# K and Q rows built from SBUF to SBUF, not through DRAM, in a cross-attention kernel with a mixture-of-experts layer

## The chip, the cores and the metric

One core of one Trainium2 chip. The time is device microseconds of one execution, the median of the runs shown. Profiled times are microseconds from the first instruction of one profiled execution.

## The reference

x is (32, 100, 256), the context (32, 361, 256). The first half is attention with 16 heads of 16 dimensions, the second a feed-forward layer with eight routed experts and a shared one:

```
x = x + tanh(g_xattn) * attention(layernorm(x), ctx, ctx)
    Q = ln(x) Wq + bq,  K = ctx Wk + bk,  V = ctx Wv + bv     (16 heads of 16)
    out = softmax(Q K^T / 4) V,  then Wo, bo
x = x + tanh(g_ffn) * moe(layernorm(x))
```

The change lies in the first half alone, between the projections of K and Q and the score matmuls.

## The kernel before

Each of the 32 batches passes five stages, one per step of a software pipeline (`phase1`): in one step, batch n+3 is projected (`bl`), n+2 is loaded into rows (`bv`), n+1 gets its row maxima (`bm`), n its scores, exponentials and product with V (`be`), and n-1 its output (`bf`). The steps in the middle are a hardware loop of three steps a turn; the first and last are written out. Every engine has its own order of a step's pieces, fixed by 16 places in it (`K_AT`, `Q_AT`, ...).

K and Q are each split into three bf16 parts whose sum is the float32 value: ScalarE evicts `kf` and part 0 (lines 572 and 573), VectorE and GpSimd form the rest (lines 741, 477, 491 for K; 494 to 497 for Q). `kp` holds K's parts as [128 rows, 3 parts, 2 halves of the 256 columns, 361 keys], a buffer for each of three batches, and `qp` Q's with 100 queries. Scores are one bf16 matmul over 6 x 16 = 96 rows, six pairs of parts:

```
K_PARTS = (0, 1, 2, 0, 1, 0)
Q_PARTS = (0, 0, 0, 1, 1, 2)
```

So `ks` has to hold, for each of 96 rows (pair of parts, dimension), all 16 heads of 361 keys, and `qs` all heads of 100 queries: the 256 columns that lie over 128 rows and two halves become 16 rows. That turn goes through DRAM. At the end of the step in which a batch is projected, SP writes `kp` to `kscr` (line 381, 541.5 KB) and `qp` to `qscr` (line 383, 150 KB). Early in the next step it reads `ks` back in three transfers of 48, 32 and 16 rows (line 369, 541.5, 361 and 180.5 KB) and `qs` in six of 16 rows (line 372, 50 KB each). The weight columns are laid out on the host with the dimension outside and the head inside (`by_dim`), so that a dimension's heads lie one after the other in DRAM.

Two more rows of `qs`, 96 and 97, hold the negated row maximum in two bf16 pieces, so that the score matmul of the next stage (line 972, 98 rows) subtracts it. TensorE computes the row scores (line 914), VectorE reduces them (717), TensorE transposes the maxima (1017, once a step, at its end), VectorE writes `mrow` (761, 763), and SP copies the two pieces into `qs` (390) as the last thing of its step. Line 972 of the next step waits for them (`m_in`), line 914 waits for `ks_in` and `qs_in`.

All DMAs are issued by SP, on one hardware queue and in program order. Its step is: context and x of batch n+4 (lines 341, 345), the loads of `ks` and `qs`, the x rows for the residual (378), the writes of `kscr`, `qscr` and of x2 (386), and the two `mrow` rows. At the second projected batch the context load stands after the loads of `ks` and `qs`; at step 1 the feed-forward weights (line 335, 3 MB) come before everything else. The second half reads x2 back and runs the feed-forward layer from about 546 us.

Of the kernel before, what the change touches and what calls it, by code (L numbers as in the profile page):

```python
# [31 lines left out]
B, SQ, SK, E = 32, 100, 361, 256  # L32
SKP = SK + 1
H, D = 16, 16
CI = E // 128
TOK = B * SQ
NE, HID, SHARED = 8, 128, 512
# [3 lines left out]
ROUTED_SCALE = 2.5  # L41
K_PARTS = (0, 1, 2, 0, 1, 0)
Q_PARTS = (0, 0, 0, 1, 1, 2)
ROWS = 6 * D
MROWS = ROWS + 2
KT = 128
# [71 lines left out]


def build(nc, x, ctx_t, g_x, g_f, wq, bq, wk, bk, wv, bv, wo, bo, gate_t, gate_b, up_t, down_t, sup_t, sdown_t, out):  # L120
    kscr = nc.dram_tensor("kscr", [B, 3, E, SK], BF16, kind="Internal").ap()
    qscr = nc.dram_tensor("qscr", [B, 3, E, SQ], BF16, kind="Internal").ap()
    x2scr = nc.dram_tensor("x2scr", [TOK, E], F32, kind="Internal").ap()

    with ExitStack() as ctx:
# [3 lines left out]
        def sem(name):  # L129
            return ctx.enter_context(nc.semaphore(name))  # L130
# [93 lines left out]
        rstd_ready, xn_ready = sem("rstd_ready"), sem("xn_ready")  # L224
        xnt_mm, xnt_ready = sem("xnt_mm"), sem("xnt_ready")
        q_mm, q_ready, q_chain, qp_ready = sem("q_mm"), sem("q_ready"), sem("q_chain"), sem("qp_ready")
        qscr_out = [sem(f"qscr_out{i}") for i in range(3)]

        ctx_in, ctx_hi_ready, ctx_ready = sem("ctx_in"), sem("ctx_hi_ready"), sem("ctx_ready")
        wkv_hi_ready, wkv_lo_ready = sem("wkv_hi_ready"), sem("wkv_lo_ready")  # L230
# [1 line left out]
        qs_in = [sem(f"qs_in{i}") for i in range(3)]  # L232
        ks_in = [sem(f"ks_in{i}") for i in range(3)]
        m_in = [sem(f"m_in{i}") for i in range(3)]
        kscr_out = [sem(f"kscr_out{i}") for i in range(3)]
        x2_out = [sem(f"x2_out{i}") for i in range(3)]
        k_mm, k_ready, kr_ready, k_chain, kp_ready = (
            sem("k_mm"), sem("k_ready"), sem("kr_ready"), sem("k_chain"), sem("kp_ready"))
# [78 lines left out]
        def _(sp):  # L317
# [39 lines left out]
            def step(bl, bv, bm, be, bf):  # L357
                second = bl is not None and static(bl.n) and bl.n == 1
                if bl is not None and not at_end(bl) and not second:
                    load_ahead(bl + 1)  # L360
                if bl is not None and at_start(bl):
                    load_rest()
                if bv is not None:

                    wait(sp, score_mm, UNITS * (bv.n - 2))
                    sp.wait_ge(kscr_out[bv.buf], (bv.round + 1) * 16)
                    kv = kscr[bv.n].rearrange("r (d h) k -> (r d) (h k)", h=H)
                    for lo, n in ((0, 3), (3, 2), (5, 1)):
                        sp.dma_start(ks[bv.buf][lo * D:(lo + n) * D, 0:H * SK], kv[0:n * D]).then_inc(ks_in[bv.buf], 16)
                    sp.wait_ge(qscr_out[bv.buf], (bv.round + 1) * 16)  # L370
                    for r in range(6):
                        sp.dma_start(qs[r * D:(r + 1) * D, bv.buf].rearrange("p h q -> p (h q)"),
                                     qscr[bv.n, Q_PARTS[r]].rearrange("(d h) q -> d (h q)", h=H)).then_inc(qs_in[bv.buf], 16)
                if second:
                    load_ahead(bl + 1)
                if bm is not None:
                    wait(sp, xb_ready, bm.n - 2)
                    sp.dma_start(xr[:, bm.buf], x[bass.ds(bm.n * SQ, SQ), :]).then_inc(xr_in[bm.buf], 16)
                if bl is not None:
                    sp.wait_ge(kp_ready, bl.n + 1)  # L380
                    sp.dma_start(kscr[bl.n].rearrange("r (a p) k -> p r a k", p=128), kp[:, bl.buf]).then_inc(kscr_out[bl.buf], 16)
                    sp.wait_ge(qp_ready, bl.n + 1)
                    sp.dma_start(qscr[bl.n].rearrange("r (a p) q -> p r a q", p=128), qp[:, bl.buf]).then_inc(qscr_out[bl.buf], 16)
                if bf is not None:
                    sp.wait_ge(x2_ready, bf.n + 1)
                    sp.dma_start(x2scr[bass.ds(bf.n * SQ, SQ), :], x2[:, bf.buf]).then_inc(x2_out[bf.buf], 16)
                if bm is not None:
                    for r, done in ((0, mhi_ready), (1, mrow_ready)):
                        sp.wait_ge(done, bm.n + 1)
                        sp.dma_start(qs[ROWS + r:ROWS + r + 1, bm.buf], mrow[:, r, :]).then_inc(m_in[bm.buf], 16)  # L390

# [146 lines left out]
        def _(act):  # L538
# [38 lines left out]
            def step(bl, bv, bm, be, bf):  # L577
                for i in range(H):
                    if not (bl or bv or bm or be) and i in FIRST_SLOTS:
                        slot((0, 0, 0), (1, 1, 0), FIRST_SLOTS[i])  # L580
                    if be is not None and SCORES_AT <= i < SCORES_AT + UNITS:
                        exp_unit(be, i - SCORES_AT)
                    if bl is not None and i == K_AT:
                        wait(act, kp_ready, bl.n)
                        wait(act, kscr_out[bl.buf], bl.round * 16)
                        for half in range(2):
                            act.wait_ge(k_mm, 2 * bl.n + half + 1)
                            split_first(kf[:, half], kp[:, bl.buf, 0, half], psum[:, K_BANK[half], 0:SK],
                                        bk_s[:, half:half + 1], k_ready)
                    if bv is not None and i in V_AT:  # L590
                        evict_v(bv, V_AT.index(i))
                    if bl is not None and i == X_AT:
                        act.wait_ge(xnt_mm, bl.n + 1)
                        wait(act, q_mm, bl.n)
                        nc.scalar.activation(xnt[:], psum[:, D2, 0:CI * SQ].rearrange("p (c q) -> p c q", c=CI),
                                             ACT.Copy).then_inc(xnt_ready, 1)
                    if bf is not None and i == ATT_AT:
                        act.wait_ge(att_t_mm, bf.n + 1)
                        wait(act, o_mm, bf.n)
                        nc.scalar.activation(att_t[:], psum[:, D1, 0:CI * SQ].rearrange("p (c q) -> p c q", c=CI),  # L600
                                             ACT.Copy).then_inc(att_t_ready, 1)
                    if bl is not None and i == Q_AT:
                        act.wait_ge(q_mm, bl.n + 1)
                        if at_start(bl):
                            act.wait_ge(weights_in, N_WEIGHTS)
                        wait(act, qp_ready, bl.n)
                        wait(act, qscr_out[bl.buf], bl.round * 16)
                        for half in range(2):
                            split_first(qf[:, half], qp[:, bl.buf, 0, half], psum[:, D2, half * SQ:(half + 1) * SQ],
                                        bq_s[:, half:half + 1], q_ready if half else None)  # L610
                    if bl is not None and i == (K_AT + 1 if at_start(bl) else SPLIT_AT) and not at_end(bl):
                        context_hi(bl + 1)
                    if be is not None and static(be.n) and be.n == B - 2 and i >= 4 and i % 2 == 0:
                        weights_hi_part(i // 2 - 2)
                    if be is not None and at_end(be) and i in (4, 6):
                        weights_hi_part(i // 2 + 4)
                    if be is not None and at_end(be) and i == FIRST_LN_AT:
                        for t in range(tiles_of(0)):
                            ln(0, 0, 0, t)
                if be is not None:  # L620
                    act.wait_ge(pv_mm, UNITS * (be.n + 1))
                    wait(act, pvt_mm, be.n)
                    nc.scalar.activation(pvt[:], psum[:, PV_BANK, 0:HPU * SQ], ACT.Copy).then_inc(pvt_ready, 1)
                if bv is not None:
                    evict_v(bv, len(V_AT))

            def weights_hi_part(n):

                if n == 0:

                    for i in range(3):
                        act.wait_ge(kscr_out[i], 16 * len(range(i, B, 3)))
                    act.wait_ge(kp_ready, B)
                    act.wait_ge(v_mm, NT * B)
                    act.wait_ge(ffn_weights_in, N_FFN)
                (w, hi, _), at = WEIGHTS[n // 4], slice(n % 4 * PART, (n % 4 + 1) * PART)
                nc.scalar.activation(hi[:, at], w[:, at], ACT.Copy).then_inc(weights_hi, 1)
# [267 lines left out]
        def _(pe):  # L905
            mm = nc.tensor.matmul

            def row_scores(b, h):

                wait(pe, max_ready, H * b.n + h - 1)  # L910
                if h == 0:
                    pe.wait_ge(qs_in[b.buf], (b.round + 1) * (6 * 16))
                    pe.wait_ge(ks_in[b.buf], (b.round + 1) * (3 * 16))
                mm(psum[0:SQ, ROW_BANK[h % 2], 0:SK], qs[0:ROWS, b.buf, h], ks[b.buf][0:ROWS, h * SK:(h + 1) * SK],  # L914
                   start=True, stop=True).then_inc(row_mm, 1)

# [259 lines left out]
```

## Time and profile before

| | |
|---|---|
| median of 3 runs | 799.83 us (798.16 to 800.46) |
| the profiled execution | 800.56 us, its span 798.8 us |
| TensorE busy (matmul) | 716.8 us, 90% |
| VectorE, ScalarE, GpSimd busy | 539.7, 512.4, 405.3 us |
| mean granted TensorE clock | 0.965 |
| moved by DMA | 101.48 MB, HBM read 71.39, written 29.21 |

The span is 1.8 us shorter than the profiled execution's time, which also holds what lies around it. Busy TensorE counts pipelined matmuls whose ends are modelled. Of the 40 equal slices (20 us each) of the span, the first 27 or so are the attention half.

### The profile page before, as it was taken

The numbers are of one execution on the slowest core, as the hardware profiler recorded it, in microseconds if no ns is written. First come the engines' busy times: TensorE is split into PE (matmuls) and PEld (weight loads), VectorE is DVE, ScalarE is ACT, GpSimd is POOL, SyncE is SP. The second block draws the span as 40 slices with busy tenths as digits, with TensorE's granted clock in tenths as the row PEclk, the third lists the DMA queues.
The fourth block names the chain that finished last, engine by engine and source line by source line (L and its number), as shares of the span: only waits on it lengthen the run. The fifth ranks groups of instructions, "written<-read, shape, count | busy, mean of one in ns | idle before, by whom it ended". The sixth has DMA issues, their size and how long they took to land.

```text
span 798.8 us, 24678 instructions
## 1 busy us (share of the span) xinstructions
PE 716.8 (90%) x8306; PEld 636.7 (80%) x8306; DVE 539.7 (68%) x1351; ACT 512.4 (64%) x1185; POOL 405.3 (51%) x451
## 2 busy tenths in 40 slices
PE   3688799899999999989899999767989999999997
PEld 2677688788888888878788888556979898989996
DVE  2376466677777776767677777575595868677675
ACT  3355476677777776767677777374656656565663
POOL 7445364555555564546456555133454545464543
PEclk9889699999999999999999999978999999999999
DMA  5889988898898989898899898500011010101000
GB/s 149 180 176 255 185 177 163 184 188 188 197 190 177 194 185 184 191 178 182 168 189 193 175 200 182 111 7 27 6 40 37 11 54 2 53 0 53 0 27 26
DMA packets 93617, 101.48 MB, mean 127 GB/s; under 512 B 35384, under 2 KB 86912, under 8 KB 90496
## 3 DMA queue, kind: packets, MB, share of 16 engines
q1 hardware_dynamic: 93572, 100.89, 59.0%
q8 instruction: 27, 0.44, 0.2%
q14 instruction: 18, 0.15, 0.1%
HBM read 71.39 MB, written 29.21 MB: 126 GB/s over the span
## 4 chain that ended last, share of the span: by engine, by line
PE 62%; DMA 14%; DVE 13%; issue 4%; SPq 3%; POOL 2%; ACT 1%; DVEq 0%; POOLq 0%; ACTq 0%
DMA qs<-mrow 11%; PE psum L972 9%; PE psum L985 9%; PE psum L914 8%; PE psum L1097 8%; PE psum L1083 7%; PE psum L961 4%; PE psum L929 4%; PE psum L1009 3%; PE psum L947 3%; DVE probs L873 2%; PE psum L995 2%; SPq L390 2%; DMA qs<-qscr 1%; DMA ctx_raw<-in_ctx_t 1%
## 5 line engine op out<-in xcount | busy, mean ns | idle before, releaser
L717 DVE TENSOR_REDUCE negmax<-psum 100x1 f32<-100x361 f32 x512 | 252.8, 526 | 96.2 <-PE psum L914 92.7
L560 ACT ACTIVATE probs<-psum 128x400 f32<-128x400 f32 x384 | 176.7, 507 | 52.2 <-PE psum L972 50.1
L914 PE MATMUL psum<-ks,qs 96*100 96x361 bf16 x512 | 155.9, 325 | 9.0 <-DMA qs<-qscr 6.0
L972 PE MATMUL psum<-qs,ks 98*128 98x100 bf16 x1536 | 134.9, 211 | 31.1 <-DMA qs<-mrow 25.5
L515 POOL TENSOR_TENSOR sq_lo<-sq,sq_hi 128x512 fp32r<-128x512 f32 (+2 forms) x84 | 99.0, 1179 | 110.5 <-ACT sq_hi L666 110.5
L972 PEld LDWEIGHTS psum<-qs,ks 98*128 98x128 bf16 x1536 | 102.1, 100 | 60.6 <-issue 29.3
L873 DVE SCALAR_TENSOR_TENSOR probs<-psum,cw,probs 128x256 f32<-128x256 f32 x200 | 83.5, 477 | 55.9 <-PE psum L1097 55.2
L661 ACT ACTIVATE probs<-psum 128x512 f32<-128x512 f32 (+2 forms) x84 | 46.4, 553 | 72.8 <-PE psum L1083 72.7
L1097 PE MATMUL psum<-down_hi,sq_hi 128*128 128x256 f32 x300 | 85.9, 286 | 6.5 <-DVE probs L873 2.7
L985 PE MATMUL psum<-probs,vs 128*32 128x100 f32 (+1 forms) x3072 | 82.7, 255 | 5.1 <-ACT probs L560 5.1
L1097 PE MATMUL psum<-down_hi,sq_lo 128*128 128x256 f32 x300 | 85.5, 285 | 0.0
L1097 PE MATMUL psum<-down_lo,sq_hi 128*128 128x256 f32 x300 | 85.3, 284 | 0.0
L985 PEld LDWEIGHTS psum<-probs,vs 128*32 128x32 f32 (+1 forms) x3072 | 67.1, 111 | 15.3 <-ACT probs L560 6.0
L914 PEld LDWEIGHTS psum<-ks,qs 96*100 96x100 bf16 x512 | 64.9, 128 | 13.9 <-DVE negmax L717 5.3
L477 POOL TENSOR_TENSOR kp<-kf,kp 128x722 bf16<-128x722 f32 x32 | 50.3, 1571 | 49.1 <-ACT kp L573 49.1
L572 ACT ACTIVATE kf<-psum,bk_s 128x361 f32<-128x361 f32 x64 | 36.1, 564 | 48.9 <-PE psum L929 48.9
L1097 PEld LDWEIGHTS psum<-down_hi,sq_hi 128*128 128x128 f32 x300 | 57.7, 192 | 11.8 <-issue 4.1
L961 PE MATMUL psum<-wv_hi,ctx_hi 128*128 128x256 f32 (+1 forms) x192 | 65.8, 343 | 1.2 <-issue 1.2
L487 POOL TENSOR_TENSOR att<-att,bv_s 100x256 f32<-100x256 f32 x32 | 27.4, 855 | 75.6 <-DVE att L736 75.6
L491 POOL TENSOR_TENSOR kp<-kr,kp 128x722 bf16<-128x722 f32 x32 | 47.9, 1498 | 32.7 <-DVE kr L741 32.4
L929 PE MATMUL psum<-ctx_hi,wk_hi 128*128 128x362 f32 x128 | 49.7, 388 | 14.1 <-POOL ctx_lo L466 7.7
L1097 PEld LDWEIGHTS psum<-down_lo,sq_hi 128*128 128x128 f32 x300 | 57.7, 192 | 2.4
(129 smaller groups left out, 1712.8 us busy)
## 6 DMA issues: line engine op xcount, KB each, us to landing
kscr<-kp SPq DMA_DIRECT2D x32, 541.5 KB, 6.2
ks<-kscr SPq DMA_DIRECT2D x32, 541.5 KB, 7.1
ctx_raw<-in_ctx_t SPq DMA_DIRECT2D x32, 361.0 KB, 4.6
ks<-kscr SPq DMA_DIRECT2D x32, 361.0 KB, 8.1
qs<-qscr SPq DMA_DIRECT2D x192, 50.0 KB, 7.4
ks<-kscr SPq DMA_DIRECT2D x32, 180.5 KB, 9.3
qscr<-qp SPq DMA_DIRECT2D x32, 150.0 KB, 5.5
xl<-in_x SPq DMA_DIRECT2D x32, 100.0 KB
```

The lines of the kernel that those rows point to most:

```text
L477: nc.gpsimd.tensor_tensor(kp[:, b, 1], kf[:], kp[:, b, 0], ALU.subtract).then_inc(k_chain, 1)
L515: nc.gpsimd.tensor_tensor(sq_lo[:, j % 3, 0:n], sq[:, j % 2, 0:n], sq_hi[:, j % 3, 0:n], ALU.subtract).then_inc(lo_ready, 1)
L560: nc.scalar.activation(probs[0:KT, i], psum[0:KT, SCORE_BANK[i % 2], 0:HPU * SQ], ACT.Exp, scale=SCALE).then_inc(exp_ready, 1)
L717: nc.vector.tensor_reduce(negmax[:, h:h + 1], psum[0:SQ, ROW_BANK[h % 2], 0:SK], axis=AX_X, op=ALU.max, negate=True).then_inc(max_ready, 1)
L873: ins = nc.vector.scalar_tensor_tensor(out=y[:, p, t], in0=psum[:, bank + t // 2, (t % 2) * E:(t % 2 + 1) * E], scalar=cw[:, p, t, i - 1:i ...
L914: mm(psum[0:SQ, ROW_BANK[h % 2], 0:SK], qs[0:ROWS, b.buf, h], ks[b.buf][0:ROWS, h * SK:(h + 1) * SK], start=True, stop=True).then_inc(row_ ...
L929: ins = mm(psum[:, K_BANK[half], 0:SKP], w, v, start=(i == 0), stop=(i == len(parts) - 1))
L961: ins = mm(psum[0:keys(t), D1, 0:E], v, w, start=(i == 0), stop=(i == len(parts) - 1))
L972: ins = mm(psum[0:KT, SCORE_BANK[u % 2], j * SQ:(j + 1) * SQ], ks[b.buf][0:MROWS, h * SK + t * KT:h * SK + (t + 1) * KT], qs[0:MROWS, b.bu ...
L985: ins = mm(psum[j * DV:(j + 1) * DV, PV_BANK, c * SQ:(c + 1) * SQ], vs[0:n, b.buf, t, c * HPU + j], probs[0:n, u, j * SQ:(j + 1) * SQ], st ...
L1083: ins = mm(psum[:, UP_BANK[j % 2], 0:n], w, v, start=(i == 0), stop=(i == len(parts) - 1))
L1097: ins = mm(psum[:, DOWN_BANK[(p + i) % 2] + t // 2, (t % 2) * E:(t % 2 + 1) * E], v[:, j % 3, at], w[:, j], start=(first and t % 2 == 0 an ...
```

## The change

`kscr` and `qscr` are gone. SP copies the parts of `kp` straight into the first 48 rows of `ks` (three parts, two halves, six transfers from 128 rows into 16), and those of `qp` into the three places of `qs` at which a part first occurs (`Q_AT_ROWS`), six transfers too. When these have landed (`kd_in`, `qd_in`), two copies within `ks` and three within `qs` fill the repeated rows. All of this stands in the step after the projection, where the loads stood. The wait for `score_mm` ahead of the loads is dropped, and ScalarE's waits before it overwrites `kp` and `qp` are for `kd_in` and `qd_in`. The weight columns are laid out by half, dimension and head within the half, so that 16 rows of `ks` are filled from 128 rows in order.

```
+HH = H // 2
+Q_AT_ROWS = (0, 3, 5)
...
-                    wait(sp, score_mm, UNITS * (bv.n - 2))
-                    sp.wait_ge(kscr_out[bv.buf], (bv.round + 1) * 16)
-                    kv = kscr[bv.n].rearrange("r (d h) k -> (r d) (h k)", h=H)
-                    for lo, n in ((0, 3), (3, 2), (5, 1)):
-                        sp.dma_start(ks[bv.buf][lo * D:(lo + n) * D, 0:H * SK], kv[0:n * D]).then_inc(ks_in[bv.buf], 16)
-                    sp.wait_ge(qscr_out[bv.buf], (bv.round + 1) * 16)
-                    for r in range(6):
-                        sp.dma_start(qs[r * D:(r + 1) * D, bv.buf].rearrange("p h q -> p (h q)"),
-                                     qscr[bv.n, Q_PARTS[r]].rearrange("(d h) q -> d (h q)", h=H)).then_inc(qs_in[bv.buf], 16)
+                    sp.wait_ge(kp_ready, bv.n + 1)
+                    for r in range(3):
+                        for half in range(2):
+                            sp.dma_start(ks[bv.buf][r * D:(r + 1) * D, half * HH * SK:(half + 1) * HH * SK],
+                                         kp[:, bv.buf, r, half]).then_inc(kd_in[bv.buf], 16)
+                    sp.wait_ge(qp_ready, bv.n + 1)
+                    for r, at in enumerate(Q_AT_ROWS):
+                        for half in range(2):
+                            sp.dma_start(qs[at * D:(at + 1) * D, bv.buf, half * HH:(half + 1) * HH].rearrange("p h q -> p (h q)"),
+                                         qp[:, bv.buf, r, half]).then_inc(qd_in[bv.buf], 16)
+                    sp.wait_ge(kd_in[bv.buf], (bv.round + 1) * (6 * 16))
+                    for at, n in ((3, 2), (5, 1)):
+                        sp.dma_start(ks[bv.buf][at * D:(at + n) * D, 0:H * SK],
+                                     ks[bv.buf][0:n * D, 0:H * SK]).then_inc(ks_in[bv.buf], 16)
+                    sp.wait_ge(qd_in[bv.buf], (bv.round + 1) * (6 * 16))
+                    for at, src in ((1, 0), (2, 0), (4, 3)):
+                        sp.dma_start(qs[at * D:(at + 1) * D, bv.buf].rearrange("p h q -> p (h q)"),
+                                     qs[src * D:(src + 1) * D, bv.buf].rearrange("p h q -> p (h q)")).then_inc(qs_in[bv.buf], 16)
...
-                if bl is not None:
-                    sp.wait_ge(kp_ready, bl.n + 1)
-                    sp.dma_start(kscr[bl.n].rearrange("r (a p) k -> p r a k", p=128), kp[:, bl.buf]).then_inc(kscr_out[bl.buf], 16)
-                    sp.wait_ge(qp_ready, bl.n + 1)
-                    sp.dma_start(qscr[bl.n].rearrange("r (a p) q -> p r a q", p=128), qp[:, bl.buf]).then_inc(qscr_out[bl.buf], 16)
...
-                        wait(act, kscr_out[bl.buf], bl.round * 16)
+                        wait(act, kd_in[bl.buf], bl.round * (6 * 16))
...
-                        wait(act, qscr_out[bl.buf], bl.round * 16)
+                        wait(act, qd_in[bl.buf], bl.round * (6 * 16))
...
-                    pe.wait_ge(qs_in[b.buf], (b.round + 1) * (6 * 16))
-                    pe.wait_ge(ks_in[b.buf], (b.round + 1) * (3 * 16))
+                    pe.wait_ge(qs_in[b.buf], (b.round + 1) * (3 * 16))
+                    pe.wait_ge(ks_in[b.buf], (b.round + 1) * (2 * 16))
...
-        return w.reshape(w.shape[:-1] + (H, D)).swapaxes(-1, -2).reshape(w.shape)
+        return w.reshape(w.shape[:-1] + (2, HH, D)).swapaxes(-1, -2).reshape(w.shape)
```

## Rows read from the trace of the kernel before

**Rows 1.** The page, DMA share in 40 slices; the chain that ended last, by line
```profile
DMA  5889988898898989898899898500011010101000
...
DMA qs<-mrow 11%; PE psum L972 9%; PE psum L985 9%; PE psum L914 8%; PE psum L1097 8%; PE psum L1083 7%; PE psum L961 4%; PE psum L929 4%; PE psum L1009 3%; PE psum L947 3%; DVE probs L873 2%; PE psum L995 2%; SPq L390 2%; DMA qs<-qscr 1%; DMA ctx_raw<-in_ctx_t 1%
```

**Rows 2.** Windows table: busy us of each engine, instructions, granted clock, DMA share, GB/s
```profile
103.90:498.50 394.60, 370.33 (x5493) 329.06 (x5488) 282.47 (x676) 285.01 (x701) 216.78 (x260) 1.00 0.90 184
285.94:300.00 14.06, 14.06 (x216) 12.62 (x213) 10.85 (x26) 10.93 (x27) 8.31 (x11) 1.00 0.85 167
300.00:316.14 16.14, 14.29 (x216) 12.54 (x213) 10.86 (x26) 10.97 (x27) 8.48 (x11) 1.00 0.99 192
```

**Rows 3.** Tile mrow, 103.9 to 498.5 us
```profile
L761 DVE CAST mrow<-psum x26: 249/250/250, 104.2 to 484.5; 16x100 bf16<-16x100 f32 x26
...
DMA to landing us min/median/max: 1.7/3.6/5.9
```

**Rows 4.** Waits of TensorE, 103.9 to 498.5 us: total, times, longest
```profile
PE psum L972 <- DMA qs<-mrow: 20.4, 19, 2.6
```

**Rows 5.** Timeline of TensorE, 299 to 307 us: start, length, instruction
```profile
299.99 0.25 PE L1017 MATMUL psum<-ident,negmax 100*16 100x100 f32 x1
...
301.15 0.48 PE L914 MATMUL psum<-ks,qs 96*100 96x361 bf16 x2 [0.19 <-issue]
...
306.27 0.34 PE L972 MATMUL psum<-qs,ks 98*128 98x100 bf16 x4 [1.66 <-DMA qs<-mrow]
```

**Rows 6.** Chain of waits, 285 to 332 us: start, length, what
```profile
286.00 0.18 PE psum L1017
...
290.25 0.20 PE psum L972 x4
```

**Rows 7.** Timeline of SP's queue, one step
```profile
300.65 1.17 SPq L390 DMA_DIRECT2D qs<-mrow  x2
302.09 0.40 SPq L341 DMA_DIRECT2D ctx_raw<-in_ctx_t  x1
302.68 0.33 SPq L345 DMA_DIRECT2D xl<-in_x  x1
303.80 1.26 SPq L369 DMA_DIRECT2D ks<-kscr  x3
305.58 2.83 SPq L372 DMA_DIRECT2D qs<-qscr  x6
308.61 0.29 SPq L378 DMA_DIRECT2D xr<-in_x  x1
313.11 0.42 SPq L381 DMA_DIRECT2D kscr<-kp  x1
314.80 0.41 SPq L383 DMA_DIRECT2D qscr<-qp  x1
315.40 0.41 SPq L386 DMA_DIRECT2D x2scr<-x  x1
```

**Rows 8.** Tile mrow, 286 to 288 us
```profile
DMA to landing us min/median/max: 2.4/2.5/2.6
```

**Rows 9.** Tile mrow, 515 to 546 us
```profile
DMA to landing us min/median/max: 1.6/1.7/1.7
```

**Rows 10.** Windows table, four more: kscr write, weights, ks loads, mostly qs loads
```profile
16.40:18.10 1.70, 0.00 (x0) 0.00 (x0) 1.14 (x4) 0.00 (x0) 1.62 (x3) 1.00 0.95 313
67.00:75.00 8.00, 7.52 (x125) 6.73 (x124) 6.08 (x14) 6.46 (x18) 4.91 (x5) 1.00 0.96 331
307.40:311.40 4.00, 4.00 (x50) 3.75 (x47) 3.82 (x9) 3.14 (x10) 0.75 (x2) 1.00 1.00 154
313.00:314.00 1.00, 1.00 (x10) 0.85 (x9) 0.82 (x2) 0.98 (x3) 0.99 (x2) 1.00 0.91 156
```

**Rows 11.** Chain of waits, 0 to 110 us
```profile
25.17 6.77 DMA ctx_raw<-in_ctx_t
...
76.56 11.51 DMA qs<-qscr
```

More of the change, by code:

```diff
@@ L120, in build @@
 def build(nc, x, ctx_t, g_x, g_f, wq, bq, wk, bk, wv, bv, wo, bo, gate_t, gate_b, up_t, down_t, sup_t, sdown_t, out):
-    kscr = nc.dram_tensor("kscr", [B, 3, E, SK], BF16, kind="Internal").ap()
-    qscr = nc.dram_tensor("qscr", [B, 3, E, SQ], BF16, kind="Internal").ap()
     x2scr = nc.dram_tensor("x2scr", [TOK, E], F32, kind="Internal").ap()
@@ L226, in build @@
         q_mm, q_ready, q_chain, qp_ready = sem("q_mm"), sem("q_ready"), sem("q_chain"), sem("qp_ready")
-        qscr_out = [sem(f"qscr_out{i}") for i in range(3)]
+        qd_in = [sem(f"qd_in{i}") for i in range(3)]
         ctx_in, ctx_hi_ready, ctx_ready = sem("ctx_in"), sem("ctx_hi_ready"), sem("ctx_ready")
@@ L234, in build @@
         m_in = [sem(f"m_in{i}") for i in range(3)]
-        kscr_out = [sem(f"kscr_out{i}") for i in range(3)]
+        kd_in = [sem(f"kd_in{i}") for i in range(3)]
         x2_out = [sem(f"x2_out{i}") for i in range(3)]
@@ L631, in weights_hi_part @@
                     for i in range(3):
-                        act.wait_ge(kscr_out[i], 16 * len(range(i, B, 3)))
+                        act.wait_ge(kd_in[i], 6 * 16 * len(range(i, B, 3)))
                     act.wait_ge(kp_ready, B)
```

## The prediction

> **What bounds the kernel now.** First the forty slices and the chain that ended last: in the attention part (the first 25 slices, 500 us) the DMA engines are eight to nine tenths busy, and the largest single link of the chain is the DMA qs<-mrow, 11% [rows 1]. Second, a table of windows, one long and two of a single step, from one L1017 to the next; a batch costs one such step. The first single step takes 14.06 us and TensorE is busy for all of it; the second does the same 216 matmuls in 16.14 us, 14.29 busy, at full granted clock both times [rows 2]. The long window holds 26 steps [rows 3] in 394.6 us, 15.18 each. So TensorE's own work sets a floor near 14.06, and 26 x 1.12 = 29 us lie above it. Third, what TensorE waited for in that stretch: above all L972 for qs<-mrow, 20.4 us in 19 waits, up to 2.6 [rows 4]. Fourth, one stalled step in time [rows 5]. I call the start of L1017 zero (299.99). The first L914 of the next round starts at 1.16, K's and V's projections follow, and then L972 stands 1.66 us for the row-maximum rows, until 6.28. In the unstalled step it started 4.25 after zero [rows 6].
>
> Why do they arrive late? On SP's queue [rows 7], kscr's write is issued at 313.11, qscr's at 314.80, x2's at 315.40; the two little qs<-mrow transfers come right behind, 316.13 being the next zero. They lie in the DMA rings behind 541.5 + 150 + 100 KB. Their median landing is 3.6 us, up to 5.9 [rows 3]; in the unstalled step it was 2.5 [rows 8], and in the last two steps, when kscr and qscr are no longer written, 1.7 [rows 9]. The second is issued 1.24 to 1.8 after zero [rows 7] (a merged row of two issues), so a landing of up to about 2.9 us costs nothing, 3.6 costs 0.7, 5.9 costs 3.
>
> **What goes.** Per batch 541.5 + 150 KB of DRAM writes and 1083 + 300 KB of DRAM reads into ks and qs: 11 issues on SP. At 313 GB/s for kscr's write alone in the rings, and 154 to 156 GB/s while ks and qs rows are loaded [rows 10], they take 1.8 + 0.5 + 7.2 + 2.0 = 11.5 us of the rings. That fits: 0.90 of 15.18 [rows 2] is 13.7 us, and context and x have the rest. The place goes too: these writes no longer stand just ahead of the qs<-mrow rows.
>
> **What comes.** Six K transfers (541.5 KB), six of Q (150 KB), two copies of K rows (541.5 KB) and three of Q rows (150 KB): 17 issues, all on SP, after the context and x loads of the next step, with a wait for landing ahead of each group of copies. Ahead of the qs<-mrow rows now stand only xr and x2, and what the copies have left in the rings. No row shows this form, 128 rows folded into 16. Its near end is kscr's write of the same pieces, 313 GB/s (1.8 us for K). But it writes into few rows, and nearest to that are the loads of ks and qs rows, 154 to 156 GB/s (3.6 us), the 313 to 314 window being mostly qs loads of 16 rows each. I take 154 for all four groups: 3.6 + 1.0 + 3.6 + 1.0 = 9.2 us, 2.3 us less ring time than now. The far end: loads into all 128 rows ran at 331 GB/s [rows 10], into few rows at 154, a factor of 0.47; the same factor once more for 16 rows gives 72 GB/s.
>
> **The new order on SP, from zero** (today's issue times from [rows 7]). Context is issued at 2.1 and x at 2.7 as now; 0.4 after that issue ends, at 3.4, comes the first K transfer. An issue takes 0.47 us (2.83 / 6), so K's are out by 6.2 and Q's by 9.0. A nearly empty transfer lands 1.7 us after issue [rows 9]; I put 1.0 to 1.2 of that before its data move and 0.7 after (an estimate). Context takes 361 KB at 331 GB/s, 1.1 us, so K's data move from about 4.6 to 8.2 and have landed at 8.9, before SP asks: the first new wait costs nothing. K's copies are issued from 9.1 to 10.0 and move from 10.3 to 13.9. Q's data are through at about 10 and landed by 11.0: the second wait holds SP for a microsecond, with xr, x2 and the qs<-mrow rows queued behind it. Q's copies are issued from 11.1 to 12.5, move behind K's until 14.9 and have landed at 15.6. SP has xr out by 12.9; x2 is ready 0.73 before the next zero, 13.3; the first mrow row is due at 14.7. So SP has about a microsecond to spare, the rings are nearly empty for the mrow rows, they land in 1.7 to 2.5 us, and L972 doesn't wait.
>
> What is late next is L914: it needs ks and qs at 1.16 after the next zero, 15.2, and they land at 15.6. From that L914 to the following L1017 TensorE has 14.06 - 1.16 = 12.9 us of work, so two steps take 15.6 + 12.9 = 28.5: **14.25 us a step**, 0.93 below today; 26 x 0.93 = 24 us.
>
> Edits costed at nothing: the other order of weight columns changes no instruction's shape. ScalarE's wait before it rewrites kp asks for the transfers of three batches before, landed over a step earlier; without that cover it would stand at L572, and TensorE's transposes of x behind it. The dropped wait for score_mm is covered by SP's own wait for mrow, which follows the last scores on TensorE.
>
> The ends of the phase: at the start a context load lies 6.77 us behind ks and qs loads [rows 11]; with half of those bytes, some 3 us less. Against it, at about 65 us the feed-forward weights (3 MB) fill the rings, and the qs rows behind them land 11.51 us after issue [rows 11]; two landings in series, 1.7 us each at the least, add about 3. I set them off. The profiled execution took 800.56 us, 0.73 above the median of the three runs; 800.56 - 24 = **776 us**. The second half (from 546 us) isn't touched.
>
> **Rivals.** (a) *Half the gain.* The copies move slower than assumed, or transfers bunch, and the rings still hold work at the next zero, so that mrow rows or ks and qs rows come half a microsecond late: 14.7 us a step, 12 us won, 788. For it: the rings go from 13.7 to 11.4 us of work in a step that shrinks to 14.25, so they stay eight tenths full.
>
> (b) *The narrow write.* K's and Q's pieces go into 16 rows at a time, slower than 154 GB/s. Price it at 100, between 72 and 154: K's data move 5.5 us and land at 10.8; K's copies start at 12.0 and take 2.4 + 1.9 (the last 16 rows are narrow too), to 16.3; Q's copies take 1.5, landed 18.5. L914's wait takes the place of L972's: (18.5 + 12.9) / 2 = 15.7 us a step, 0.52 above today, **814 us**. At 72 GB/s it would be 17.3 a step and 856. It decides where the copies land later than 2 x 15.18 - 12.9 = 17.5 after zero, near 114 GB/s. Against it: the 156 GB/s of the window that is mostly loads into 16 rows. For it: those loads came one engine after another out of a long queue, while the new ones start together. The Trainium skill, SBUF — State Buffer, section "Door 1: The DMA port swizzle", says that DMA bandwidth goes by how many of 16 ports the partitions reach, and that 16 partitions reach four, measured at 104 GB/s. By that figure this rival comes true, at some 810 us as an estimate; the trace agrees that few rows are slower than 128, but doesn't show, at 156, that 16 are that slow.
>
> (c) *Nothing moves.* Between (a) and (b) lies the case in which L914's wait just replaces L972's: about 800.
>
> **How the numbers follow.** Forecast 0.48, (a) 0.22, (c) 0.07, (b) 0.23. A measurement of this kernel tells about 0.3%, 2.4 us, from no change: faster 0.70, same 0.07, slower 0.23. The best case is TensorE's floor, 29 us, and 3 at the start: 768; I put the low end at 766. The high end reaches past (b)'s price, 818; left out are (b) nearer its far end, and surprises.
>
> **What would show it.** Right: no L972 wait for qs<-mrow worth naming, qs<-mrow landing in 1.7 to 2.5 us, steps of 14.1 to 14.4, a DMA share near 0.8 in the long window, SP standing about a microsecond at Q's landing and hardly at K's. Wrong: L914 waiting for qs or ks in most steps, SP waiting several microseconds for K's landing, steps above 15.2. The granted clock should stay at its upper level in the long window; if L914 stalls for several us it could fall, which would add to (b).

## The result, and the profile after

The changed kernel takes **868.22 us** (median of 10 runs, 864.02 to 871.52) against 800.14 for the kernel before (10 runs, 797.84 to 807.53): a ratio of 1.0823 over all executions (the two medians give 1.085), 95% interval 1.078 to 1.0866. The forecast was 776, the range ended at 818. The profiled execution took 869.67 us, its span 867.9.

The page of the kernel after, first what answers to [rows 1]: DMA share in 40 slices, HBM traffic, the chain that ended last by engine and by line.

```profile
DMA  6789777788788787878788878860001101011000
...
HBM read 26.07 MB, written 6.55 MB: 38 GB/s over the span
...
SPq 41%; PE 23%; DMA 15%; DVE 10%; issue 6%; POOL 3%; ACT 1%; POOLq 0%; DVEq 0%
SPq L369 12%; DMA qs<-qp 10%; SPq L382 10%; SPq L374 9%; PE psum L1102 7%; PE psum L1088 6%; SPq L395 3%; DMA ks<-kp 3%; DVE probs L878 2%; PE psum L934 2%; SPq L341 2%; PE psum L919 2%; PE psum L990 1%; SPq L345 1%; PE psum L977 1%
```

The way through DRAM is gone as intended (71.39 MB read became 26.07), and so is qs<-mrow from the chain. In its place stands a queue to which the forecast gave time to spare: SP issuing transfers, 41% of the chain, most of it at L369, L374 and L382. In the kernel before, the chain was TensorE's and the mrow transfer's [rows 1].

The windows table, the same 26 steps as in [rows 2], then a stretch in which only the direct writes of K ran (columns as in [rows 2]).

```profile
111.50:566.50 455.00, 392.35 (x5488) 348.37 (x5488) 283.56 (x676) 282.83 (x701) 216.40 (x260) 0.94 0.82 119
347.50:350.50 3.00, 3.00 (x37) 2.85 (x36) 2.62 (x6) 2.86 (x8) 2.08 (x2) 1.00 1.19 110
```

The 26 steps take 455.0 us, 17.5 each, against 394.6 and 15.18. That is 60.4 of the 69.1 us between the two spans; 7.6 more lie before the first of these steps (111.5 against 103.9) and 1.1 behind the last. The rings (the 16 DMA engines, by the column DMA share) are less busy than before (0.82 against 0.90) and yet carry only 119 GB/s where they carried 184. The direct writes of K run at 110 GB/s with the rings full (1.19: the packets' times overlap).

What TensorE waited for in these 26 steps (total, times, longest), and the landing of the mrow rows in the same stretch:

```profile
PE psum L919 <- DMA qs<-qs: 62.6, 26, 4.7
```

```profile
DMA to landing us min/median/max: 1.6/1.8/3.4
```

L977, which is L972 of the kernel before, no longer waits; the mrow rows land in 1.8 us instead of 3.6 [rows 3]. L919 (L914 before) waits instead, 2.4 us in every step, for the Q copies. What SP waited for in the same steps, and below it two of its waits in the 26 steps of the kernel before:

```profile
SPq L378 <- DMA ks<-kp: 34.6, 24, 2.7
SPq L382 <- DMA qs<-qp: 2.1, 9, 0.4
SPq L395 <- DVE mrow L766: 1.0, 2, 0.6
```

```profile
SPq L381 <- POOL kp L491: 84.8, 26, 5.8
SPq L390 <- DVE mrow L761: 25.7, 26, 1.5
```

In the kernel before, SP stood 84.8 us for the parts of K and 25.7 us for mrow, in every step; it was early. Now it waits 1.0 us in all for mrow: it is late. It waits for hardly anything but its own transfers, so it looks like the loop that sets the step; the experiments test that.

Timeline of SP's queue, one step of it (start, length, transfers), as [rows 7] for the kernel before.

```profile
343.81 0.41 SPq L341 DMA_DIRECT2D ctx_raw<-in_ctx_t  x1
344.41 0.30 SPq L345 DMA_DIRECT2D xl<-in_x  x1
344.76 3.82 SPq L369 DMA_DIRECT2D ks<-kp  x6
348.62 3.80 SPq L374 DMA_DIRECT2D qs<-qp  x6
354.02 1.19 SPq L378 DMA_DIRECT2D ks<-ks  x2
355.31 3.25 SPq L382 DMA_DIRECT2D qs<-qs  x3
358.79 0.32 SPq L388 DMA_DIRECT2D xr<-in_x  x1
359.32 0.31 SPq L391 DMA_DIRECT2D x2scr<-x  x1
359.77 1.16 SPq L395 DMA_DIRECT2D qs<-mrow  x2
361.22 0.40 SPq L341 DMA_DIRECT2D ctx_raw<-in_ctx_t  x1
```

From one context load to the next 17.41 us pass. Read it as a sum: 0.95 to the first K transfer, 3.86 for six of K, 3.80 for six of Q, 1.60 of standing for K's landing (352.42 to 354.02), 1.29 for two copies, 3.48 for three, 0.98 for xr and x2, 1.45 for the mrow rows.

### The profile page after: what moved, and what is told of

The parts are those of the page before. It is cut to its first block, busy times and chain, and to the rows that moved or that the text cites. A ratio compares the mean times of both kernels' runs of the same rounds, so it can differ in the third digit from the quotient of the medians.

```text
span 867.9 us, 24465 instructions
## 1 busy us (share of the span) xinstructions
PE 738.4 (85%) x8306; PEld 655.8 (76%) x8306; DVE 540.9 (62%) x1351; ACT 509.7 (59%) x1185; POOL 404.7 (47%) x451
## 3 DMA queue, kind: packets, MB, share of 16 engines
HBM read 26.07 MB, written 6.55 MB: 38 GB/s over the span
## 4 chain that ended last, share of the span: by engine, by line
SPq 41%; PE 23%; DMA 15%; DVE 10%; issue 6%; POOL 3%; ACT 1%; POOLq 0%; DVEq 0%
SPq L369 12%; DMA qs<-qp 10%; SPq L382 10%; SPq L374 9%; PE psum L1102 7%; PE psum L1088 6%; SPq L395 3%; DMA ks<-kp 3%; DVE probs L878 2%; PE psum L934 2%; SPq L341 2%; PE psum L919 2%; PE psum L990 1%; SPq L345 1%; PE psum L977 1%
## 5 line engine op out<-in xcount | busy, mean ns | idle before, releaser
L919 PE MATMUL psum<-ks,qs 96*100 96x361 bf16 x512 | 161.7, 338 | 84.0 <-DMA qs<-qs 81.0
L977 PE MATMUL psum<-qs,ks 98*128 98x100 bf16 x1536 | 134.4, 211 | 4.6 <-DMA qs<-mrow 2.7
L919 PEld LDWEIGHTS psum<-ks,qs 96*100 96x100 bf16 x512 | 64.3, 131 | 96.1 <-issue 82.8
L977 PEld LDWEIGHTS psum<-qs,ks 98*128 98x128 bf16 x1536 | 101.8, 100 | 30.0 <-ACT probs L565 8.2
L459 POOL TENSOR_TENSOR vareps<-meanvar,eps_s 100x1 f32<-100x1 f32 (+3 forms) x39 | 7.5, 191 | 153.8 <-DVE meanvar L713 153.7
L934 PE MATMUL psum<-ctx_hi,wk_hi 128*128 128x362 f32 x128 | 58.4, 456 | 14.7 <-POOL ctx_lo L471 8.5
```

Of the source, the lines that this page charges most:

```text
L934: ins = mm(psum[:, K_BANK[half], 0:SKP], w, v, start=(i == 0), stop=(i == len(parts) - 1))
L977: ins = mm(psum[0:KT, SCORE_BANK[u % 2], j * SQ:(j + 1) * SQ], ks[b.buf][0:MROWS, h * SK + t * KT:h * SK + (t + 1) * KT], qs[0:MROWS, b.bu ...
```

## The experiments

The theory after this reading had two parts: SP's issues cost more than I priced, and the write into 16 neighbouring rows is slow, which shows as SP's wait for K and in the Q copies. Its rivals were each part alone. Two edits, alone and together, take them apart. "Merged" writes both halves of a part in one transfer (6 direct issues instead of 12). "Spread" lays row group r on partitions r, r+6, r+12 and so on, where the 16 rows were neighbours. On the chip of these runs the kernel before took 813.15 us.

**Spread.** K's copies become three, everything else keeps its count.

```
-ks[bv.buf][r * D:(r + 1) * D, half * HH * SK:(half + 1) * HH * SK]
+ks[bv.buf][r:ROWS:6, half * HH * SK:(half + 1) * HH * SK]
...
-qs[at * D:(at + 1) * D, bv.buf, half * HH:(half + 1) * HH]
+qs[at:ROWS:6, bv.buf, half * HH:(half + 1) * HH]
...
-for at, n in ((3, 2), (5, 1)):
+for at, src in ((3, 0), (4, 1), (5, 0)):
...
```

> Only the rows move: part r's 16 rows of ks and qs stand 6 apart (row = 6 x dimension + place) instead of next to each other; same bytes, same pieces, same twelve direct issues and two landing waits, one K copy more. Theory SP (SP's own queue is the loop: issues of 0.64 us each, two landing waits, 17.4 us a step): the issues stay, K's landing wait of 1.5 us goes, one issue of 0.6 comes: about 16.5 us a step, 835 to 850 us. Theory narrow write (16 neighbouring rows take data at 100 GB/s, and all else follows from that): pieces of 722 B fall from 108 to about 40 ns, K's rows land before SP asks, steps fall to 14.1 to 14.8, 772 to 790 us.

801.5 us, ratio 0.9847 (0.9769 to 0.9925): between what the two theories gave, and below the changed kernel by far. One step on SP's queue, its waits between 113 and 500 us, then the windows table, of the same 387 us and of a stretch with K's direct writes:

```profile
304.13 0.41 SPq L341 DMA_DIRECT2D ctx_raw<-in_ctx_t  x1
...
305.08 3.80 SPq L369 DMA_DIRECT2D ks<-kp  x6
308.93 3.80 SPq L374 DMA_DIRECT2D qs<-qp  x6
312.88 1.82 SPq L378 DMA_DIRECT2D ks<-ks  x3
314.74 1.87 SPq L382 DMA_DIRECT2D qs<-qs  x3
...
319.14 0.41 SPq L341 DMA_DIRECT2D ctx_raw<-in_ctx_t  x1
```

```profile
SPq L395 <- DVE mrow L766: 0.3, 1, 0.3
SPq L382 <- DMA qs<-qp: 0.2, 1, 0.2
```

```profile
113.00:500.00 387.00, 360.00 (x5314) 318.72 (x5316) 273.08 (x654) 273.45 (x678) 210.38 (x252) 0.99 0.50 137
307.00:310.00 3.00, 3.00 (x38) 2.87 (x36) 2.82 (x7) 2.61 (x8) 1.99 (x3) 1.00 0.71 172
```

The rings are half empty (0.50, the long window), SP no longer stands for a landing, the three Q copies take 1.87 us to issue and not 3.25. K's writes run at 172 GB/s with the rings only 0.71 busy, so that is no limit of the spread form. Still SP goes round in 15.01 us and waits 0.5 us in the whole stretch: its issues alone cost nearly what a step of the kernel before took. So the narrow write is worth 2.4 us a step here (17.41 to 15.01), and SP's queue is a bound of its own behind it.

**Merged**, with neighbouring rows:

```
-for r in range(3):
-    for half in range(2):
-        sp.dma_start(ks[...][r * D:(r + 1) * D, half * HH * SK:(half + 1) * HH * SK], kp[:, bv.buf, r, half])
+for r in range(3):
+    sp.dma_start(ks[...][r * D:(r + 1) * D, 0:H * SK], kp[:, bv.buf, r].rearrange("p a k -> p (a k)"))
...
-        return w.reshape(w.shape[:-1] + (2, HH, D)).swapaxes(-1, -2).reshape(w.shape)
+        return w.reshape(w.shape[:-1] + (HH, 2, D)).swapaxes(-3, -2).swapaxes(-1, -2).reshape(w.shape)
```

> The two halves of each part go in one transfer: six direct issues instead of twelve, pieces of 1444 and 400 B, weight columns ordered to fit; the 16 neighbouring rows stay. Theory SP: 6 x 0.64 = 3.8 us less issuing a step; K's data still take 5 us, so part of it comes back as landing wait, 1.5 growing to 3 or 4: about 15.5 to 16.2 us a step, 815 to 835 us. Theory narrow write: the rows take their data no faster, so K's and Q's copies are issued when they are now: at most 1 us a step less, 845 to 868 us.

826.31 us, ratio 1.0145 (1.0067 to 1.0224), inside what the theory of SP's queue gave. What SP waited for between 113 and 500 us, and two lines of its timeline:

```profile
SPq L376 <- DMA ks<-kp: 93.4, 24, 4.7
```

```profile
306.41 1.90 SPq L372 DMA_DIRECT2D qs<-qp  x3
312.33 1.18 SPq L376 DMA_DIRECT2D ks<-ks  x2
```

Six issues fewer are 3.8 us, but SP now comes sooner to K's landing, which itself comes only some 1.3 us sooner, and stands there 3.9 us at a time (93.4 / 24) where the mean was 1.3 (34.6 / 26). Two thirds of the saving turn into a wait.

**Both:**

> Both edits. Theory SP: 17.4 - 3.8 (issues) - 1.5 (landing) + 0.6 (one copy more) = 12.7 us of SP a step, below TensorE's 14.06: TensorE is the bound again, steps of 14.1 to 14.4, 768 to 782 us, faster than before the change. Theory narrow write: the same as for the spread rows alone, 772 to 790. If SP's queue were held by something else than issues and these landings, it stays above 800.

762.41 us, ratio 0.9358 (0.9285 to 0.9431), faster than both theories gave. Window of the middle steps, and SP's waits in it:

```profile
113.00:439.00 326.00, 325.65 (x4881) 292.05 (x4872) 251.51 (x605) 251.50 (x624) 193.38 (x232) 1.00 0.54 149
```

```profile
SPq L376 <- DMA ks<-kp: 33.6, 23, 2.1
SPq L393 <- DVE mrow L764: 28.4, 23, 1.5
```

TensorE is busy for 325.65 of 326.00 us: the floor of 14.0 us a step, with SP waiting for mrow again in every step. With spread and merged together the change does what it was forecast to do, and more.

**The changed kernel again**, beside the next variants, on a chip on which the kernel before took 814.34 us:

> The changed kernel once more, beside the others of this set on the same chip. SP's queue full: no idle time on SP in the middle of the phase other than the wait for K's landing, some 17.4 us a step, ratio to before near 1.08. Both theories say the same of this one; it is the yardstick.

868.75 us, ratio 1.0655 (1.062 to 1.0691). The changed kernel is as on the first chip; the kernel before is slower here, so ratios are compared within a chip only.

**No copies.** All six row groups are written straight from `kp` and `qp`, merged, 12 issues, no wait for a landing on SP; first with neighbouring rows, then six apart.

```
-for r in range(3):
-    sp.dma_start(ks[bv.buf][r * D:(r + 1) * D, 0:H * SK], kp[:, bv.buf, r]...).then_inc(kd_in[bv.buf], 16)
-sp.wait_ge(kd_in[bv.buf], (bv.round + 1) * (3 * 16))
...
+for r in range(6):
+    sp.dma_start(ks[bv.buf][r * D:(r + 1) * D, 0:H * SK], kp[:, bv.buf, K_PARTS[r]]...).then_inc(ks_in[bv.buf], 16)
```

> All six row groups of ks and of qs are written straight from kp and qp, halves merged, twelve issues, no copies, no landing wait on SP; the 16 neighbouring rows stay. SP has 1.2 + 12 x 0.64 + 2.2 = 11 us to do a step. Theory SP alone: TensorE is the bound, 14.0 to 14.3 us a step, 758 to 775 us. Theory narrow write (100 GB/s into 16 neighbouring rows): 1083 KB of K take 11 us and 300 KB of Q 3 us of the rings, with context and x 16.5 us a step, L919's successor waits for ks or qs, 825 to 850 us. If SP's landing waits were all that the narrow write did, the first holds.

> The same with the rows 6 apart. Both theories: SP 11 us a step, rings 1.4 x 1083 / 541 of what K's spread pieces take, still under 12 us: TensorE's floor of 14.0 us a step, and no landing waits at the start of the phase: equal to the merged, spread kernel or up to 8 us faster, 755 to 765 us. If copies from SBUF rows were cheaper for the rings than pieces from kp, it is slower than that one in the early steps, where the feed-forward weights fill the rings.

Neighbouring rows: 797.94 us, ratio 0.9783 (0.9739 to 0.9827), which neither single theory gave. Six apart: **758.6 us, ratio 0.9316 (0.928 to 0.9352)**. Windows of the first, then of the second, each with its stretch of K's writes:

```profile
113.00:500.00 387.00, 363.29 (x5349) 323.28 (x5348) 274.44 (x657) 274.48 (x680) 211.30 (x254) 0.98 0.90 136
312.00:318.00 6.00, 6.00 (x105) 5.39 (x104) 4.89 (x11) 5.11 (x16) 4.02 (x6) 1.00 1.10 132
```

```profile
113.00:500.00 387.00, 378.13 (x5700) 336.19 (x5692) 297.39 (x708) 294.32 (x724) 217.65 (x258) 0.99 0.60 141
316.00:319.00 3.00, 3.00 (x43) 2.70 (x45) 2.88 (x7) 2.44 (x8) 0.98 (x3) 1.00 1.07 245
```

The same transfers, issued by the same instructions, into 16 neighbouring rows run at 132 GB/s and into rows six apart at 245. In the narrow one SP is free, and the rings are the bound instead (0.90): K's 1083 KB take 8.2 us of a step, and L907, the row scores, waited for qs<-qp 12 times, 20.1 us in all.

The six kernels without DRAM side by side, in us (the kernel before: 813.15 and 814.34 on the two chips they ran on):

| | 16 neighbouring rows | rows six apart |
|---|---|---|
| two halves, copies (the change) | 868.75 | 801.5 |
| merged, copies | 826.31 | 762.41 |
| merged, no copies | 797.94 | 758.6 |

Both columns and rows count: the write is one cause, the issues and the waits between them another. Merging has a second effect that these runs don't separate: a piece of K grows from 722 to 1444 bytes, and with neighbouring rows the write ran at 132 GB/s in the direct kernel, at 110 in the changed one.

**Was the detour through DRAM ever the trouble?** Four runs on the kernel before. First, its mrow transfers issued on ScalarE's queue, since they were late behind the writes:

```
-sp.dma_start(qs[ROWS + r:ROWS + r + 1, bm.buf], mrow[:, r, :])...
...
+nc.scalar.dma_start(qs[ROWS + r:ROWS + r + 1, bm.buf], mrow[:, r, :])...
```

> The kernel before (K and Q through DRAM), with one edit: the two little transfers of row maxima into qs are issued on ScalarE's DMA queue instead of last on SP's. If they were late because they lay in SP's rings behind kscr's, qscr's and x2's writes, they now land in about 2 us, L972 stops waiting and a step falls from 15.18 to 14.1 to 14.4: 770 to 782 us. If they were late because the DMA engines are busy whatever the ring, L972 waits as before: 795 to 802 us.

897.72 and 906.11 us in the two faster of four executions, ratio 1.1081 (1.0956 to 1.1207) for these: much worse, and outside both expectations. The other two took 911.39 and 921.69; the profile is of the longest, so its rows aren't used, and why the kernel is so slow stays open. The edit also makes ScalarE wait for mrow in its own order of work, ahead of its last eviction of V, so it doesn't test the second queue alone.

Second, kscr's and qscr's writes moved behind the mrow transfers:

> The kernel before, with kscr's and qscr's writes issued behind the two row-maximum transfers instead of ahead of them. If the maxima were late because they lay behind those writes in SP's rings, they now land in 1.7 to 2.5 us and L972 doesn't wait; ks and qs are loaded some 3 us later in the step and L914 waits for them in part: 14.3 to 15.5 us a step, 780 to 812 us. If the busy engines made them late, wherever they stand, L972 waits as before and the later loads are added: above 815 us.

853.59 us, ratio 1.0487 (1.0442 to 1.0533), a miss: the mrow rows behaved as expected, the total did not. What TensorE and SP waited for between 113 and 500 us, and the landing of the mrow rows there:

```profile
PE psum L914 <- DMA qs<-qscr: 40.1, 12, 4.4
```

```profile
SPq L369 <- DMA kscr<-kp: 46.5, 16, 4.4
```

```profile
DMA to landing us min/median/max: 1.6/2.5/6.1
```

L972's wait went, but the loads now come behind later writes, and L914 waits up to 4.4 us.

Third, rows six apart, still through DRAM, `ks` loaded in six transfers:

```
-for lo, n in ((0, 3), (3, 2), (5, 1)):
-    sp.dma_start(ks[bv.buf][lo * D:(lo + n) * D, 0:H * SK], kv[0:n * D])...
+for r in range(6):
+    sp.dma_start(ks[bv.buf][r:ROWS:6, 0:H * SK], kscr[bv.n, K_PARTS[r]]...)
...
```

> The kernel before, through DRAM, with rows six apart: row group r of ks and qs lies on partitions r, r+6, r+12 ..., so that ks is loaded in six transfers of 16 rows instead of three of 48, 32 and 16; qs stays at six. If neighbouring rows held the loads of the kernel before down too (154 to 156 GB/s there), ks and qs land sooner, the rings are less full when the two mrow rows are issued, line 972 waits less: about 14.1 to 14.4 us a step and a ratio of 0.94 to 0.96 to the kernel before. If the limit of 16 neighbouring rows bites only where both ends are in SBUF, or the loads were limited by the DRAM side or their pieces, nothing moves: 15.1 to 15.3 us a step and a ratio of 0.99 to 1.01. Three more issues of some 0.4 us on SP should not matter either way, since SP waits for mrow at its step's end.

797.29 us against 812.45 on that chip, ratio 0.9816 (0.9757 to 0.9875): a small gain, between the two expectations. Windows, the second with little but loads of `ks`, then TensorE's wait between 113 and 500 us and the landing of the mrow rows:

```profile
113.00:500.00 387.00, 361.49 (x5350) 320.52 (x5348) 275.35 (x660) 277.18 (x680) 211.31 (x253) 0.99 0.75 183
305.00:308.00 3.00, 3.00 (x22) 2.60 (x21) 1.22 (x3) 1.47 (x3) 0.00 (x0) 0.50 1.13 297
```

```profile
PE psum L972 <- DMA qs<-mrow: 24.9, 22, 2.4
```

```profile
DMA to landing us min/median/max: 2.7/3.9/5.5
```

The loads went from 154 GB/s [rows 10] to 297, the rings from 0.90 to 0.75, and L972 waited no less: the mrow rows land in 3.9 us as in the kernel before (3.6), while with the two writes behind them they landed in 2.5, the rings 0.89 busy (the run before this one). So what delayed them in the kernel before was not that the rings were nine tenths full, but that the writes stood just ahead of them. The dearer issues show here too: the twelve spread loads take SP 7.7 us (3.93 + 3.79) where nine took 4.1 [rows 7], and SP waits for K's parts only 8.5 us in all where it waited 84.8. What part of the missing gain that is wasn't tried.

Fourth, both:

> The kernel before, through DRAM, with rows six apart and with the writes of kscr and qscr issued behind the two mrow rows. With late writes alone TensorE waited for qs<-qscr at line 914 and the steps alternated between 14.0 and 20 us; with spread rows alone the loads landed in about half the time, but the mrow rows still lay behind the two writes and line 972 waited 30.9 us. If these two are all that holds the kernel before above TensorE's floor, the mrow rows land in 1.7 to 2.5 us, the spread loads come in time for line 914, and the steps are 14.0 to 14.5 us: a ratio of 0.935 to 0.965. If the way through DRAM (a write, its landing, a load, its landing, in one step) is too long in itself, line 914 waits again and the steps are 15 to 17 us: a ratio of 0.99 to 1.03.

812.37 us against 800.63 on that chip, ratio 1.016 (1.0089 to 1.0231). Two starts of SP's loads of `ks`, SP's waits between 113 and 500 us, and the landing of the mrow rows there:

```profile
301.01 3.88 SPq L368 DMA_DIRECT2D ks<-kscr  x6
...
316.37 3.91 SPq L368 DMA_DIRECT2D ks<-kscr  x6
```

```profile
SPq L368 <- DMA kscr<-kp: 27.4, 15, 2.0
SPq L366 <- DMA kscr<-kp: 17.5, 9, 2.1
```

```profile
DMA to landing us min/median/max: 1.7/1.7/2.1
```

The mrow rows land in 1.7 us now, but SP waits 1.9 us in nearly every step for kscr's landing ((27.4 + 17.5) / 24), and its round is 15.36 us long (301.01 to 316.37). None of the through-DRAM orders tried here reached the floor; without DRAM and with spread rows two of three did.

**A better version.** In the direct, spread kernel the steps (from one transpose of the maxima to the next) are at the floor but for the first few, and two of those, in which the feed-forward weights arrive, stand out. Their four loads were moved to two late steps:

```
-phase1(sp, step, {1: load_ffn_weights, B - 3: load_first, B: load_second})
+phase1(sp, step, {B - 5: lambda: load_ffn_weights(0), B - 4: lambda: load_ffn_weights(2), B - 3: load_first, B: load_second})
```

> The direct, spread kernel (no copies, rows six apart), with the four feed-forward weight loads (3 MB) moved from step 1 to two of the last projected steps, two loads each. In the direct, spread kernel steps 1 and 2 took 20.3 and 19.5 us, the others 14.0 to 14.1. If the weights in the rings are what stretches those two, they fall to some 14 to 15 us and the total to 745 to 752, less what the two later steps with weights lose (up to 3 us each). If the weights stretch any step they stand in by as much, or the first steps are long for another reason (the pipeline filling), the total stays at 755 to 762.

**752.46 us against 812.45 on that chip, ratio 0.9254 (0.9197 to 0.9311)**, the fastest here. The two early steps, 20.3 and 19.5 us in the kernel without this edit, fell to 14.0 each, as expected if the weights stretched them; one of the late ones grew to 18.5.

## Why the prediction was wrong

**The step that failed first: "An issue takes 0.47 us (2.83 / 6)", and with it "SP has about a microsecond to spare".** That price came from loads out of DRAM. The trace of before held transfers of the new kind, from SBUF to SBUF, in every step: two qs<-mrow in 1.17 us [rows 7], 0.58 each. The direct transfers came 0.64 apart (3.82 / 6). For the twelve direct transfers and K's two copies that makes 8.95 us (3.86 + 3.80 + 1.29) where I had 6.5: 2.45 more.

**Second, "the first new wait costs nothing".** I took 154 GB/s for writes into 16 rows; they ran at 110 in the changed kernel. K's copies waited 1.60 us in the step shown, 34.6 / 26 = 1.3 in the mean. The wait for Q, on which the forecast spent 1.1 us, all but went (2.1 us in 26 steps).

**Third, "Q's copies are issued from 11.1 to 12.5".** Three issues took 3.25 us, not 1.4. Spreading the rows brought them to 1.87, so 1.4 us of it come with the neighbouring rows as well.

Together, from the first K transfer to xr: forecast 9.1 us (3.4 to 12.5 after zero), measured 14.03 (344.76 to 358.79): 2.45 more for the issues, 1.5 for K's landing, 2.1 for Q's copies, 1.1 less for Q's landing. With 3.4 for the rest of SP's step, the forecast's round would be 12.5 us, inside a step of 14.25; the real one is 17.4.

**What was missing is a rival: SP's own queue as the loop.** I built every rival on a landing. SP's whole round at 0.64 an issue is 17 x 0.64 + 3.4 = 14.3 us, already the forecast's step of 14.25. So nothing was to spare for what the narrow write adds on that queue, 1.6 us at K's landing and 1.4 for Q's copies: 17.3. It took both. The spread run, 18 issues and no wait, goes round in 15.01 us (ratio 0.985); the narrow run without copies, in which SP is free, has a ratio of 0.978; each is slightly faster than the kernel before, and with both gone the ratio is 0.932.

**The start of the phase.** The forecast set two terms there off against each other at nothing. In the changed kernel 7.6 of the 69.1 us lie ahead of the 26 steps; which of the terms was off wasn't taken apart.

**Rival (b)** had the mechanism of the other half. Its 100 GB/s was near the 110 measured, but by its own break-even (114 GB/s) that rate would have cost almost nothing; it gave 814 and not 868 because it kept 0.47 an issue and took SP's round for no bound. Its objection, that 156 GB/s in the loads spoke against so low a rate, was weak: the run through DRAM with spread rows shows those loads held down by their neighbouring rows too, 154 against 297 (there in six transfers instead of three). The Trainium skill, SBUF — State Buffer, section "Door 1: The DMA port swizzle", gives 104 GB/s for 16 neighbouring partitions, which reach four of 16 ports; by its formula rows six apart from 0 to 90 reach 13. The runs agree in the order, and 110 GB/s lies near its figure. The merged write into neighbouring rows ran at 132, above it, and there the measurement decides; rows six apart ran at 245.

**What held.** The mrow rows land in 1.8 us (1.7 to 2.5 said), L972's wait is gone, L914 is late next (by 2.4 us in every step, far more than forecast), HBM traffic falls, and the second half is untouched (1.1 us). The DMA share of 0.82 ("near 0.8") came out by luck: 0.82 of 17.5 us is 14.4 us of the rings' work in a step, where the forecast had 11.4 in 14.25. The signs named for a wrong forecast, steps above 15.2 and L914 waiting in most of them, are what the profile shows. The floor, 14.06 us, is right: two variants run at it. The reasoning that the mrow rows were late behind the writes is supported by the two runs that moved them; that full rings made them late is not.

The granted clock fell as feared. The window behind one stall of the changed kernel, and TensorE's timeline at its start:

```profile
343.29:347.10 3.81, 3.81 (x14) 3.67 (x15) 1.94 (x6) 1.01 (x2) 0.74 (x2) 0.56 0.62 177
```

```profile
343.29 0.48 PE L919 MATMUL psum<-ks,qs 96*100 96x361 bf16 x2 [1.66 <-DMA qs<-qs]
...
343.78 0.51 PE L934 MATMUL psum<-ctx_lo,wk_hi 128*128 128x362 f32 x1
```

The same instruction in the spread kernel:

```profile
304.08 0.33 PE L934 MATMUL psum<-ctx_lo,wk_hi 128*128 128x362 f32 x1
```

TensorE had stood 1.66 us for the Q copies, and then ran mostly at the lower level (1.2 GHz; mean 0.56 of full speed), 0.51 us a matmul against 0.33. It can hardly have added to the time, since SP hardly waited for TensorE's maxima (1.0 us for mrow in 26 steps).

## What to carry to other kernels

When a change turns a few transfers into many, add up the whole round of the engine that issues them, at a price measured on the nearest such transfer, and hold it against the step: it is a candidate for the loop like any other engine. Where the order of rows is free, put 16 rows onto partitions that are spread, not neighbours: that was worth 39 to 67 us in the three versions without DRAM. And when issues are saved, look at which landing the queue then reaches sooner: two thirds of what merging saved came back as a wait until the transfers were faster too.

## What the runs showed of the hardware that was not expected

An issue's price on SP isn't fixed: 0.47 us from DRAM into 16 neighbouring rows [rows 7], 0.65 from DRAM into rows six apart (3.91 / 6 above), 0.64 from SBUF into either. So it isn't only where the source lies; what sets it wasn't tried.

The same copy's issue took longer behind full rings: three Q copies 3.25 us with neighbouring rows, 1.87 with spread ones. That SP is held back by the transfers ahead would fit, and wasn't tested by itself.

The Trainium skill, DMA: Bandwidth & Descriptors, section "Issuing engines are not separate DMA queues", calls the sequencer's time to initiate a DMA usually small relative to the DMA itself. For a single transfer that holds here (0.64 us for a K piece that lands 5.0 us after issue, the median in the profile). For their sum on one queue it doesn't: 14.6 of 17.41 us of SP's round are issues, and with rows spread and the rings half empty they set the step alone.
